# Context attention of two layers: four batches in one phase of 64 heads

### What does this kernel compute?

```python
q, k, v = heads(x @ Wq), heads(context @ Wk), heads(context @ Wv)
q, k = rope(rms_norm(q)), rope(rms_norm(k))   # layer 0 only
s = q @ k.T                                   # 256 x 4096 for each head
s = s + position_bias                         # layer 1 only
x = x + softmax(s) @ v @ Wo
```

### What was edited?

Layers 0 and 1 run all four batches as one phase: head 0 to 63, slot 0 to 511, with two slots more at the end. Guard products, shift row, key loads and values pass from one batch to the next like from one head to the next. A unit of the next batch's projections begins every six slots, so that 16 units take the first 98 or so of a batch's 128 slots. The product with Wo (`turn`, `apply`) stands in the slots of the batch after. `weigh` follows its exponential by two slots instead of one, with four buffers for the exponentials instead of three. The shift row is made in slot 6, after slots 7 and 0 to 5 have taken the guard products. Keys are loaded in two column halves with a semaphore each, the near half three heads ahead. All users of PSUM bank 7 claim it in turn, each waiting for what read it last. Layer 2 keeps its phases.

```diff
+    def place(self, u):
+
+        c = u // CT
+        return c * KC // S, c % (S // KC), u % CT
...
     def product_used(self, pe, u):
         pe.wait_ge(self.copied, u + 1)
-        if u % CT == CT - 1:
-            pe.wait_ge(self.mean_done, u // CT + 1)
-            pe.wait_ge(self.log_done, u // CT + 1)
+
+    def sum_used(self, pe, c):
+        pe.wait_ge(self.mean_done, c + 1)
+        pe.wait_ge(self.log_done, c + 1)
...
+def load_half(sp, keys, kstack, h, slot, half, landed):
+
+    columns = slice(half * S // 2, (half + 1) * S // 2)
+    for part, (first, count) in enumerate(K_RUNS):
+        src = keys[part, h * D:(h + 1) * D, columns].unsqueeze(0).to_broadcast([count, D, S // 2])
+        sp.dma_start(kstack[first * D:(first + count) * D, slot, columns], src).then_inc(landed, 16)
+
+
+def attend_context(core, keys, values, qstacks, queries_of, kstack, bias, wo, coming):
...
+    BU, HEADS = H * EU, B * H
+    UNITS = HEADS * EU
...
-    if coming is None:
-        GUARDS, SHIFT_AT = (2, 3, 2, 3, 2, 2, 2, 0), 7
-    elif rope:
-        GUARDS, SHIFT_AT = (1, 3, 3, 3, 2, 2, 2, 0), 7
-    else:
-        GUARDS, SHIFT_AT = (3, 3, 2, 2, 3, 3, 0, 0), 6
-    V_AT = 5 if rope else 4
-    units_of = [range(sum(GUARDS[:e]), sum(GUARDS[:e + 1])) for e in range(EU)]
...
+    PERIOD, PS, LAG = 6, 4, 2
+    VALUES_AT = (3, 10) if rope else (3, 9)
+    SUM_AT, FREE, NEW_END = 9, (2, 5, 8) if rope else (2, 5, 8, 11), H * PERIOD + 2
+
+    def new_unit(i, offsets):
+
+        b, r = i // BU, i % BU
+        for f in range(CT):
+            c, rest = divmod(r - offsets[f], CT * PERIOD)
+            if b < B - 1 and rest == 0 and 0 <= c < NK:
+                return CT * (NK * b + c) + f
+        return None
+
+    def both(offset):
+
+        return offset, offset + PERIOD
+
+    def new_chunk(i, offset):
+
+        u = new_unit(i, (offset, -1000))
+        return None if u is None else u // CT
+
+    def gap(i):
+
+        while i // BU < B - 1 and i % BU < NEW_END and i % BU % (CT * PERIOD) not in FREE:
+            i += 1
+        return i
+
+    OUTPUT = {gap(EU * (head + 1) + 3): head for head in range(HEADS - 1)}
+    TURN = {gap(BU * (b + 1) + 6 + EU): b for b in range(B - 1)}
+    APPLY = {gap(BU * (b + 1) + 6 + (2 + t) * EU): (b, t) for b in range(B - 1) for t in range(QT)}
+    QUERY_AT = 2 * EU
+    GUARDS = (3, 2, 3, 2, 2, 2, 0, 2)
+
+    def guards(i):
+
+        e, ahead = i % EU, i // EU + 1 + (i % EU == EU - 1)
+        first = 0 if e == EU - 1 else GUARDS[-1] + sum(GUARDS[:e])
+        return [(ahead, first + k) for k in range(GUARDS[e]) if i < UNITS and ahead < HEADS]
...
+        p = sb([P, PS, 4 * T])
+        att, attT = core.xn, sb([P, CT, T])
...
+            STORE_AT = (19, 21) if rope else both(4)
+            LOAD_AT = 12 if rope else 11
...
+                new.load_chunk(sp, 0)
+                for head in (1, 2):
+                    load_half(sp, keys[0], kstack, head, head, 0, near_in[head])
+                    load_half(sp, keys[0], kstack, head, head, 1, far_in[head])
+                new.load_chunk(sp, 1)
+                for i in range(UNITS):
+                    head, e = i // EU, i % EU
+                    for half in range(2):
+                        if e == EU // 2 * (1 - half) and head + 3 - half < HEADS and head >= half:
+                            sp.wait_ge(qk, i)
+                            b, h = divmod(head + 3 - half, H)
+                            if h == 0 and half == 0:
+                                new.all_stored(sp, b)
+                            load_half(sp, keys[b], kstack, h, head % 3 if half == 0 else (head + 2) % 3, half,
+                                      (near_in, far_in)[half][(head + 3 - half) % 3])
+                    if i % BU == QUERY_AT and i // BU + 1 < B:
+                        b = i // BU + 1
+                        sp.dma_start(qstacks[b % 2][0:SHIFT], queries_of(b)).then_inc(queries_in, 16)
+                    chunk = new_chunk(i, LOAD_AT)
+                    if chunk is not None and chunk + 2 < new.chunks:
+                        new.load_chunk(sp, chunk + 2)
+                    if new_unit(i, STORE_AT) is not None:
+                        new.store(sp, new_unit(i, STORE_AT))
...
+                held = []
+
+                def claim_spare(*until):
+
+                    for sem, value in held:
+                        pe.wait_ge(sem, value)
+                    held[:] = until
...
+                    if g == 0 and head >= 1:
+                        pe.wait_ge(near_in[head % 3], 16 * KEY_DMAS * keys_loads(head))
+                        pe.wait_ge(shift_done, head)
+                    if g == NK // 2 and head >= 1:
+                        pe.wait_ge(far_in[head % 3], 16 * KEY_DMAS * keys_loads(head))
...
+                def output(head):
+
+                    claim_spare((out_done, head + 1))
+                    pe.wait_ge(taken, head + 1)
...
+                def turn(b):
+
+                    claim_spare((att_copied, b + 1))
+                    pe.wait_ge(out_done, H * (b + 1))
...
+                def apply(b, t):
+
+                    claim_spare((added, QT * b + t + 1))
+                    pe.wait_ge(att_copied, b + 1)
...
+                def new_keys(i):
+
+                    for k in range(CT):
+                        u = new_unit(i, both(k))
+                        if u is not None:
+                            if k == 0:
+                                claim_spare((new.copied if rope else new.rest_done, u + 1))
+                            new.multiply(pe, u, k)
+                    if rope and new_chunk(i, SUM_AT) is not None:
+                        chunk = new_chunk(i, SUM_AT)
+                        claim_spare((new.mean_done, chunk + 1), (new.log_done, chunk + 1))
+                        new.sum_heads(pe, chunk)
+                    for t in range(2):
+                        u = new_unit(i, (VALUES_AT[0] + t, VALUES_AT[1] + t))
+                        if u is not None:
+                            if t == 0:
+                                claim_spare((new.v_done, u + 1))
+                            new.multiply_values(pe, u, t)
...
+                for g in range(GUARDS[-1]):
+                    guard(1, g)
+                for i in range(UNITS + LAG):
+                    head, e = i // EU, i % EU
+                    coming_guards = guards(i)
+                    if coming_guards and e != EU - 1:
+                        guard(*coming_guards[0])
+                    if i < UNITS:
+                        scores(i)
+                    for coming_guard in coming_guards[e != EU - 1:2 - (e == EU - 1)]:
+                        guard(*coming_guard)
+                    if i >= LAG:
+                        weigh(i - LAG)
+                    for coming_guard in coming_guards[2 - (e == EU - 1):]:
+                        guard(*coming_guard)
+                    new_keys(i)
+                    if i < UNITS and e == 6 and head + 1 < HEADS:
+                        shift(head + 1)
+                    if i in OUTPUT:
+                        output(OUTPUT[i])
+                    if i in TURN:
+                        turn(TURN[i])
+                    if i in APPLY:
+                        apply(*APPLY[i])
+                output(HEADS - 1)
+                turn(B - 1)
+                for t in range(QT):
+                    apply(B - 1, t)
...
+                for g in range(GUARDS[-1]):
+                    maxima(1, g)
+                for i in range(UNITS + LAG):
+                    head, e = i // EU, i % EU
+                    coming_guards = guards(i)
+                    if i < UNITS and e == 6 and head + 1 < HEADS:
+                        negate(head + 1)
+                    if coming_guards:
+                        maxima(*coming_guards[0])
+                    if i < UNITS and e == 0 and bias is not None:
+                        add_near(head)
+                    for coming_guard in coming_guards[1:]:
+                        maxima(*coming_guard)
+                    new_keys(i)
+                    if i < UNITS and e == 6 and head + 1 < HEADS:
+                        place_shift(head + 1)
+                    if i in OUTPUT:
+                        finish(OUTPUT[i])
+                    if i in APPLY:
+                        add_output(*APPLY[i])
+                finish(HEADS - 1)
+                for t in range(QT):
+                    add_output(B - 1, t)
...
+                        if i >= PS:
+                            act.wait_ge(pv, i - PS + 1)
...
+                    if e == 1 and head >= 1:
+                        take(head - 1)
...
+            coming = dict(w=wk, w_v=wv, v=[values[(b + 1) % 2] for b in range(B - 1)],
+                          source=lambda b, i: context(b + 1)(i), dest=[keys[b + 1] for b in range(B - 1)], rope=k_rope)
+            attend_context(core, keys, values, qstacks, queries_of, kstack, tiles, wo, coming)
+            return
```

(197 more changed lines are left out.)

204 lines of the change are left out of this document (55 added, 149 removed).

### What does the profiler show before the change?

How to read it: one execution, slowest core, us unless ns; L and a number is a source line. 1 busy time by engine, 2 the same in 40 slices (tenths; PEclk the granted TensorE clock), 3 DMA queues, 4 the chain that set the end, 5 groups by cost and what they waited for, 6 DMA issues and landing times. The chain is left out here.

```text
span 6801.9 us, 97601 instructions
## 1 busy us (share of the span) xinstructions
PE 5643.6 (83%) x33972; PEld 3134.5 (46%) x33972; DVE 3996.0 (59%) x8291; ACT 3088.2 (45%) x7696; POOL 1155.7 (17%) x1204
## 2 busy tenths in 40 slices
PE   5798999979578839999988899688887788787977
PEld 3344444333245524444434555333333366566844
DVE  5575666747631137676766233498898766553721
ACT  3465555530023305454544211498898933562111
POOL 4333332003243241010100000311110000001500
PEclk8899999988799969999998899899998799898998
DMA  4323232130178733232211111432232100323400
GB/s 120 95 82 92 80 98 72 54 129 0 49 247 258 257 100 87 78 91 80 85 46 37 33 36 35 132 93 89 79 99 63 43 28 7 61 55 133 144 15 26
DMA packets 323068, 579.69 MB, mean 85 GB/s; under 512 B 33182, under 2 KB 228644, under 8 KB 303764
## 3 DMA queue, kind: packets, MB, share of 16 engines
q1 hardware_dynamic: 304244, 523.36, 26.7%
q0 software_dynamic: 18336, 50.09, 2.0%
HBM read 441.46 MB, written 131.89 MB: 84 GB/s over the span
## 5 line engine op out<-in xcount | busy, mean ns | idle before, releaser
L2881 DVE TENSOR_REDUCE t<-banks 128x1 f32<-128x512 f32 x2048 | 1347.9, 688 | 362.8 <-PE banks L2760 297.6
L2989 ACT ACTIVATE t<-banks 128x1024 f32<-128x1024 f32 x1024 | 1049.6, 1025 | 702.2 <-PE banks L2788 548.9
L3220 ACT ACTIVATE t<-banks,t 128x256 f32<-128x256 f32 x2048 | 940.0, 532 | 74.5 <-DVE t L3157 51.9
L2760 PE MATMUL banks<-t 96*128 96x512 bf16 x2048 | 790.9, 394 | 135.7 <-PEq L67 79.8
L3157 DVE TENSOR_REDUCE t<-banks 128x4 f32<-128x1024 f32 x512 | 623.5, 1219 | 95.8 <-PE banks L3103 54.3
L2801 PE MATMUL banks<-t 128*17 128x256 f32 x8192 | 642.4, 385 | 16.4 <-ACT t L2957 13.5
L2788 PE MATMUL banks<-t 97*128 97x256 bf16 x4096 | 619.4, 273 | 0.0
L3220 ACT ACTIVATION_READ_ACCUMULATOR t<-banks,t 128x1 f32 x2048 | 506.5, 264 | 0.0
L2788 PEld LDWEIGHTS banks<-t 97*128 97x128 bf16 x4096 | 387.4, 98 | 221.3 <-issue 77.9
L2760 PEld LDWEIGHTS banks<-t 96*128 96x128 bf16 x2048 | 197.2, 97 | 624.6 <-DVE t L2881 419.7
L3116 PE MATMUL banks<-t 128*17 128x256 f32 x4096 | 326.9, 405 | 157.7 <-DVE t L3168 106.8
(11 more groups left out here) (440 smaller groups left out, 9076.1 us busy)
## 6 DMA issues: line engine op xcount, KB each, us to landing
t<-in_L_ffn_w SPq DMA_DIRECT2D x127, 640.0 KB, 5.7
t<-scratch_k SPq DMA_DIRECT2D x192, 384.0 KB
t<-scratch_k SPq DMA_DIRECT2D x192, 256.0 KB
scratch_k<-t SPq DMA_DIRECT2D x128, 384.0 KB, 15.5
xn_feat<-in_ctxT SPq DMA_DIRECT2D x80, 512.0 KB, 15.7
t<-in_ctxT SPq DMA_DIRECT2D x48, 512.0 KB
scratch_k<-t SPq DMA_DIRECT2D x192, 128.0 KB, 2.4
t<-scratch_k SPq DMA_DIRECT2D x192, 128.0 KB
```

The lines of the kernel that those rows point to most:

```text
L2760: mm = nc.tensor.matmul(ps[:, 4 + g % 2, :], qstack[0:SHIFT, h, t * P:(t + 1) * P], kstack[0:SHIFT, slot(h), kc * KC:(kc + 1) * KC], start ...
L2881: nc.vector.tensor_reduce(gm[:, h % 2, g // NK, g % NK:g % NK + 1], ps[:, 4 + g % 2, :], AX.X, ALU.max).then_inc(max_done, 1)
L2989: nc.scalar.activation(p[:, i % 3, :].rearrange("p (b t) -> p b t", b=2), ps[:, 2 * (i % 2):2 * (i % 2) + 2, :], ACT.Exp).then_inc(exp_don ...
L3220: nc.scalar.activation(p[:, i % SL, j * T:(j + 1) * T], ps[:, 2 * (i % 3) + j // 2, (j % 2) * T:(j % 2 + 1) * T], ACT.Exp, bias=nm[:, i % ...
```

### What were the times without the change?

| | before |
|---|---|
| time, median of 3 runs (lowest, highest) | 6808.01 us (6805.21, 6847.6) |
| the profiled execution: its time, its span | 6803.82 us, 6801.9 us |
| TensorE matmuls, busy | 5643.6 us (83%) |
| VectorE, busy | 3996.0 us (59%) |
| ScalarE, busy | 3088.2 us (45%) |
| GpSimd, busy | 1155.7 us (17%) |
| DMA queues, share of 16 engines' span | 26.7% + 2.0% + 0.4% |

### Faster or slower?

Faster: a run takes 1.4% less time than it did.

The changed kernel takes 6723.98 us (median of four runs, 6722.86 to 6730.47), the kernel before 6827.81 us in the runs beside it (6805.21 to 6857.92). The ratio on record is 0.9857, with a 95% interval of 0.9821 to 0.9893. The runs of the kernel before spread over 53 us, and its profiled execution (6803.82 us) lies at their lower end. The two profiled executions differ by 6801.9 - 6721.5 = 80.4 us; the traces divide that sum, so the rest goes by them.

A forecast was written before the change was run, and what follows sets the result against it. The prediction took TensorE to bound the kernel inside batches and nothing between them. Savings of 85 + 61 = 146 us in layers 0 and 1, plus a small gain of 15 us, led to 6645 us, range 6585 to 6705.

The forecast's parts named there:

- small gain of 15 us: Inside the heads: weighing two slots behind the exponential and a shift row no longer ending the head save an estimated 15 us.
- Between batches nothing bounds: At three boundaries in each layer: the drain holds 11.2 us of TensorE work in 25 us; drain, barrier and fill go.
- Inside a batch TensorE bounds both layers: Inside batches: TensorE busy 268.1 of 272 us in layer 0's steady heads, VectorE at 70%, and 80% in the last batch.
- Layer 0 takes 1098 us as one stream: Layer 0, from 1183 us: 63 x 14.7 + 48 x 3.4 = 1089 us, 1098 with three Wo products; saves 85 us.
- Layer 1 takes 1048 us as one stream: Layer 1, from 1108.8 us: 63 x 15.5 + 48 x 1.3 = 1039 us, 1048 with three Wo products; saves 61 us.
- First fill and last drain remain: At the two ends of the stream: the first fill and last drain stay, with no saving counted.
- The strongest way to the other side: Bank 7: 0.5 us more wait at some 200 claims a layer loses about 200 us, ending near 6850; slower given 0.03.

### Why was the prediction right in direction and wrong in size?

The main cause of the measured outcome: removing the batch boundaries gains what it should, and layer 1 gives its share back, because the units (the projections of the next batch's keys and values, 16 in a batch) no longer fall into the slots where they were hidden. They now begin every six slots while the guard products, whose row maxima VectorE reads, repeat every eight (a head has eight slots), and the guard products themselves have moved to other slots. A unit of 3.46 us of matmuls, about half hidden before, is now hardly hidden. With one unit a head and the guard products back in their old slots, inside the same stream, layer 1 took 1047.5 us instead of 1122.7, and the kernel 6654 us. That run leaves out the keys of three batches, because at one unit a head the last units of a batch begin after the next batch's first keys are asked for: the run shows the cause, not a kernel that could be used.

The direction was right: by the ratio on record the kernel is 1.4% faster. The sum of the prediction saved 161 us. The profiled executions differ by 80: 12 us are missing in layer 0, 75 in layer 1, a small gain of 15 us was not seen, and 21 us went outside the stretches that were summed.

- *Between batches nothing bounds, and drain, barrier and fill go away.* Right. The step over a boundary fell from 50.5 to 14.2 us in layer 0 and from 39.8 to 15.2 us in layer 1.
- *Inside a batch TensorE bounds both layers.* Only in part. Heads without units took 15.3 us in layer 1 and held about 11.8 us of matmuls; with VectorE's reads half as long they took 14.1 us.
- *Layer 0 takes 1098 us as one stream.* Near: 1110.1 us. The sum put a unit at 3.4 us, as if the 15 heads of the mean held a unit each; they held 14, for the first two units of a batch stood ahead of its first shift row. A unit costs (18.4 - 14.4) = 4.0 us before and 4.1 after; 48 units are some 34 us more than summed, and heads without units are 0.35 us shorter than summed, which gives 22 back. Units come every six slots here too. Their price hardly rose, since it was nearly full before: a unit of layer 0 is some 4.3 us of matmuls.
- *Layer 1 takes 1048 us as one stream.* This is the step that failed: 1122.7 us. The terms were 63 heads at 15.5 us and 48 units at 1.3 us. The heads hold (15.3 us), the units do not: they cost 3.2 us each. The prediction read 1.3 us as the price of a unit, but it was the price of a unit at one a head, in the slots with three guard products. It took it that the head's length would otherwise stay, "since both engines are near full", and left out that units and guard products would no longer meet in the same slots. Either repair alone does little: units at one a head, with the new guard slots, left layer 1 at 1105.8 us; old guard slots, with units every six slots, at 1124.2 us. Both together give 1047.5 us. That this is within 1 us of the forecast is luck in part: in that run heads without units took 15.1 us, 25 us less over 63 heads than summed, and a unit cost 1.8 us, 24 us more over 48 units.
- *A small gain of 15 us from weighing two slots behind and from an earlier shift row.* Not seen: heads without units took 15.3 us in layer 1 before and after, and 14.4 and 14.3 us in layer 0.
- *First fill and last drain remain.* Not quite: 9 us went ahead of the first shift row of layer 0, where units used to stand among the guard products, and 12 between and behind the two stretches.
- *The strongest way to the other side, 0.5 us at each claim of bank 7.* It acted, but small: waits for VectorE's last read of that bank delay the output by about 0.3 us a head in the 36 heads of layer 1 that carry units, some 11 us in all.

How far each part of TensorE's lost time carries the 75 us is known only from distances between matmul starts, not from a run for each: 3.15 us lost in each of the 12 heads of a batch that carry its units and 3.4 in each of the other four, against 1.7 in all 16 with both edits, make 24 us a batch. Halving VectorE's reads of the guard products, with all else as changed, left layer 1 at 1077.5 us: it shortened heads with units by 0.4 us and heads without units by 1.2 us, so waits for these reads are a part of the loss and not all of it. The four bare heads alone are 4 x (3.4 - 1.7) = 7 of the 24. Units crowded into fewer heads and yet in step with the guard products were not tried, so what crowding would cost by itself stays open.

### What carries over to other kernels?

The price of work slipped into a schedule is the price of its place. Where two patterns share an engine, read from the trace what each piece hides behind, and keep each piece in such a place, or price it at its full length. Equal periods are not enough: one unit a head with the guard products in their new slots gave 16 of the 75 us. When a merge of phases moves the time less than the boundaries were worth, compare the length of one steady round before and after: busy shares hardly show it.

### What did the runs show that was not expected?

A piece of a projection in layer 1 costs 0.1 us more when it follows `weigh` than when it follows a guard product (0.97 and 0.87 us to the next start). Behind a guard product its first weight load starts ahead of its first matmul; behind `weigh` both start together (changed kernel, timeline; PEld is a weight load):

```profile
2619.31 0.73 PEld L2472 LDWEIGHTS banks<-t,xn_feat 128*128 128x128 f32 x4 [0.42 <-DVE t L2500]
2619.31 1.13 PE L2472 MATMUL banks<-t,xn_feat 128*128 128x256 f32 x4
...
2621.97 0.85 PEld L2472 LDWEIGHTS banks<-t,xn_feat 128*128 128x128 f32 x4
2622.20 1.03 PE L2472 MATMUL banks<-t,xn_feat 128*128 128x256 f32 x4
```

The Trainium skill, TensorE: Matmul & The Clock Gate, section "Step-by-step: what each phase is for", has weight loads pulled ahead of matmuls in flight, so that the next weights load while this tile's matmul runs. The trace agrees where a guard product stands ahead (0.23 us ahead), and shows no such lead behind `weigh`. A wait ahead of the piece does not explain it. The second piece of a unit's values has no wait of its own in the code, and with one unit a head it too has no lead behind `weigh` and takes 0.97 us to the next start (2605.49 to 2606.46):

```profile
2605.49 0.73 PEld L2472 LDWEIGHTS banks<-t,xn_feat 128*128 128x128 f32 x4 [0.42 <-issue]
2605.49 1.13 PE L2472 MATMUL banks<-t,xn_feat 128*128 128x256 f32 x4
...
2606.46 0.60 PE L2841 MATMUL banks<-t 97*128 97x256 bf16 x4
```

What does explain it stays open.

And two edits, one unit a head and guard products in their old slots, gave 16 us and nothing alone and 75 us together. Had only one part been undone at a time, both causes would have been dropped.
